# A vision-transformer tower on one core: the second layer of its last stage computed as three products of rounded parts

**Profiler page.** How to read it: one execution, slowest core, us unless ns; L and a number is a source line. 1 busy time by engine, 2 the same in 40 slices (tenths; PEclk the granted TensorE clock), 3 DMA queues, 4 the chain that set the end, 5 groups by cost and what they waited for, 6 DMA issues and landing times. The chain is left out here.

```text
span 1128.1 us, 28217 instructions
## 1 busy us (share of the span) xinstructions
PE 1075.9 (95%) x10569; PEld 906.9 (80%) x10569; DVE 746.4 (66%) x1589; ACT 591.1 (52%) x1070; POOL 497.6 (44%) x703
## 2 busy tenths in 40 slices
PE   8999999899998999998999988987999989999997
PEld 8988898588886889876777767655888878999997
DVE  4667676488885787755777766853888854455533
ACT  0333233378784555645777755754788843322331
POOL 3456655377774322116766641211777741111110
PEclk9999999999999999999999998999999999999999
DMA  9642331133331111100000004761233212222321
GB/s 283 167 166 99 139 124 57 43 86 101 93 93 43 44 56 32 52 29 1 3 3 2 3 3 150 236 216 34 73 107 108 75 44 72 72 58 57 82 62 43
DMA packets 101197, 90.57 MB, mean 80 GB/s; under 512 B 20439, under 2 KB 94746, under 8 KB 100060
## 3 DMA queue, kind: packets, MB, share of 16 engines
q1 hardware_dynamic: 101084, 89.03, 26.3%
HBM read 54.27 MB, written 34.74 MB: 79 GB/s over the span
## 5 line engine op out<-in xcount | busy, mean ns | idle before, releaser
L539 POOL TENSOR_TENSOR patch_hT_low<-patch_hT,patch_hT_high 128x512 fp32r<-128x512 f32 x48 | 65.6, 1386 | 12.8 <-DVE patch_hT_high L588 12.5
L224 PE MATMUL last_ps_f<-weights_fc,last_hT 128*128 128x192 f32 x384 | 67.0, 328 | 0.8 <-ACT last_hT L1996 0.8
L224 PE MATMUL patch_ps_patch<-front_patch_w,patch_raw 128*128 128x192 f32 x384 | 65.1, 326 | 2.7 <-DMA patch_raw<-in_patches 2.7
L224 PEld LDWEIGHTS patch_ps_patch<-front_patch_w,patch_raw 128*128 128x128 f32 x384 | 62.5, 190 | 3.6 <-issue 1.7
L224 PEld LDWEIGHTS last_ps_f<-weights_fc,last_hT 128*128 128x128 f32 x384 | 62.2, 190 | 2.6 <-ACT last_hT L1996 1.7
L1996 ACT ACTIVATE last_hT<-last_ps_h,weights_ffn_shift 128x512 f32<-128x512 f32 x48 | 33.1, 689 | 58.9 <-PE last_ps_h L277 58.9
L2024 POOL TENSOR_TENSOR last_rstd<-last_vare,last_power 128x4 f32<-128x4 f32 x8 | 8.1, 1014 | 122.6 <-DVE last_vare L2057 122.6
L512 ACT ACTIVATE patch_hT<-patch_ps_h,weights_ff_b 128x512 f32<-128x512 f32 x48 | 33.1, 690 | 54.2 <-PE patch_ps_h L277 48.3
L920 POOL TENSOR_TENSOR ffn_probs<-ffn_probs,ffn_rtotal 128x768 f32<-128x768 f32 x32 | 47.1, 1473 | 26.8 <-DVE ffn_rtotal L980 26.8
L920 POOL TENSOR_TENSOR tok_probs<-tok_probs,tok_rtotal 128x768 f32<-128x768 f32 x32 | 47.1, 1473 | 26.6 <-DVE tok_rtotal L980 26.5
L1478 POOL TENSOR_TENSOR mlp_x2b<-weights_group_x,weights_ff_b 128x192 f32<-128x192 f32 x32 | 19.1, 602 | 83.5 <-DVE mlp_h L1534 83.4
(11 more groups left out here) (327 smaller groups left out, 3374.5 us busy)
## 6 DMA issues: line engine op xcount, KB each, us to landing
patch_raw<-in_patches SPq DMA_DIRECT2D x8, 1536.0 KB, 8.5
scratch_y<-front_yT SPq DMA_DIRECT2D x16, 384.0 KB, 3.2
weights_part_xs<-scratch_y SPq DMA_DIRECT2D x16, 384.0 KB, 3.5
scratch_zn<-router_znT SPq DMA_DIRECT2D x16, 384.0 KB, 3.8
weights_part_xs<-scratch_zn SPq DMA_DIRECT2D x16, 384.0 KB, 3.5
ffn_res<-scratch_zb SPq DMA_DIRECT2D x16, 200.0 KB, 2.9
scratch_x<-patch_x SPq DMA_DIRECT2D x8, 384.0 KB, 4.2
tok_res<-scratch_x SPq DMA_DIRECT2D x16, 192.0 KB, 2.6
```

The lines of the kernel that those rows point to most:

```text
L224: last = pe.matmul(out, a, b, start=(n == 0), stop=(n == len(lhs) - 1))
L539: pool.tensor_tensor(hT_low[:, k, :], hT[:, k % HRING, :], hT_high[:, k, :].bitcast(F32), ALU.subtract).then_inc(h_low, 1)
```

**Old kernel.**

| what | value |
|---|---|
| median of 3 timed runs | 1141.55 us |
| the profiled execution's own time | 1130.14 us |
| its span in the profile | 1128.1 us |
| TensorE products (PE) busy, whole span | 1075.9 us, 95% |
| VectorE (DVE) busy | 746.4 us, 66% |
| ScalarE (ACT) busy | 591.1 us, 52% |
| GpSimd (POOL) busy | 497.6 us, 44% |
| PE / DVE / ACT busy of the 20 us from 1040 to 1060 us | 20.00 / 9.61 / 7.37 us |
| second layer of the last stage, fp32, 128x192 | 384 records, 67.0 us |
| GpSimd subtraction into fp32r, 128x512, in the patch stage | 1386 ns mean |
| VectorE addition out of PSUM, 128x192, in the last stage | 353 ns mean |
| VectorE normalising of one tile (L2061), 1022 to 1060 us | 757 ns mean |
| the same at the start of the stage, four tiles | 1.25 us |

**Reference program.**

```python
xf = _ln(h, ln2_g, ln2_b)
ff = _gelu(xf @ fc1_w.T + fc1_b) @ fc2_w.T + fc2_b      # 192 -> 768 -> 192
out = h + bits[:, :, 1:2] * ff
down = jnp.einsum('bnd,krd->bknr', out, lra_down)       # 192 -> 3 x 64
up = jnp.einsum('bknr,kdr->bknd', down, lra_up)
out = out + jnp.einsum('bknd,bnk->bnd', up, one_hot(indices, 3))
```

**Patch.** Each hidden chunk is rounded to fp32r by ScalarE right behind its Gelu (`hT_high`), and VectorE computes the rest (`hT_low`). The weights are split once, at the start of the stage: ScalarE rounds, GpSimd subtracts (`fc2_pair`, high and low side by side). Each tile then takes six products of 384 columns (high with both parts of the weights) and behind them six of 192 columns (low with the high weights), and VectorE adds two halves of the bank instead of one. VectorE's statistics of the next group are regrouped, and the rests stand between them.

```diff
@@ -1861,6 +1861,9 @@
         xn = mem.sb("xn", [P, TILES, DIM])
         xT = mem.sb("xT", [P, 3, GROUP], F32R)
         hT = mem.sb("hT", [P, KM, GROUP])
+        hT_high = mem.sb("hT_high", [P, KM, GROUP], F32R)
+        hT_low = mem.sb("hT_low", [P, KM, GROUP], F32R)
+        fc2_pair = mem.sb("fc2_pair", [P, KM, 2, DIM], F32R)
         ffb = mem.sb("ffb", [P, 2, DIM])
         out = mem.sb("out", [P, TILES, DIM])
         outT = mem.sb("outT", [HALF, 2, GROUP])
@@ -1882,8 +1885,10 @@
         xt_high = mem.sem("xt_high")
         xt_ready = mem.sem("xt_ready")
         hidden, gelued = mem.sem("hidden"), mem.sem("gelued")
+        fc2_high, fc2_split = mem.sem("fc2_high"), mem.sem("fc2_split")
+        h_high, h_low = mem.sem("h_high"), mem.sem("h_low")
         summed = mem.sem("summed")
-        biased = mem.sem("biased")
+        half_biased, biased = mem.sem("half_biased"), mem.sem("biased")
         out_ready = mem.sem("out_ready")
         o_turned, ot_ready = mem.sem("o_turned"), mem.sem("ot_ready")
         downed, down_ready = mem.sem("downed"), mem.sem("down_ready")
@@ -1928,8 +1933,17 @@
 
                 def second(i, t):
                     wait(pe, biased, TILES * (i - 2) + t - 1)
-                    layer(pe, ps_f[t % 2][:, 0:DIM], [hT[:, k, span(t, P)] for k in range(KM)],
-                          [w["fc2"][:, k, :] for k in range(KM)]).then_inc(summed, 1)
+                    for k in range(KM):
+                        if t == 0:
+                            wait(pe, h_high, KM * (i - 2) + k + 1)
+                        pe.matmul(ps_f[t % 2][:, 0:2 * DIM], hT_high[:, k, span(t, P)],
+                                  fc2_pair[:, k, :, :].rearrange("p a n -> p (a n)"), start=(k == 0), stop=False)
+                    for k in range(KM):
+                        if t == 0:
+                            wait(pe, h_low, KM * (i - 2) + k + 1)
+                        last = pe.matmul(ps_f[t % 2][:, 0:DIM], hT_low[:, k, span(t, P)], fc2_pair[:, k, 0, :],
+                                         start=False, stop=(k == KM - 1))
+                    last.then_inc(summed, 1)
 
                 def turn(i, active):
                     if active(2):
@@ -1946,7 +1960,8 @@
                         wait(pe, xt_ready, 2 * (i - 1) if not isinstance(i, int) else 2 * min(i - 1, GROUPS))
                         transposes(out, ps_t, o_turned)
                     if active(2):
-                        wait(pe, gelued, KM * (i - 1))
+                        if isinstance(i, int) and i == 2:
+                            pe.wait_ge(fc2_split, 1)
                         second(i, 0)
                     if active(1):
                         wait(pe, normed, i)
@@ -1987,14 +2002,19 @@
             @block.scalar
             def _(act):
                 load_table(act, w, 5, ACT.Gelu)
+                act.activation(fc2_pair[:, :, 0, :], w["fc2"][:, :, :], ACT.Copy).then_inc(fc2_high, 1)
 
                 def turn(i, active):
                     if active(2):
                         for k in range(KM):
                             wait(act, hidden, KM * (i - 2) + k + 1)
-                            wait(act, summed, TILES * (i - 2))
+                            wait(act, h_low, KM * (i - 3) + k + 1)
                             act.activation(hT[:, k, :], ps_h[k % 2][:, :], ACT.Gelu,
                                            bias=w["ffn_shift"][:, FC1_COL + k:FC1_COL + k + 1]).then_inc(gelued, 1)
+                            if k == 0:
+                                wait(act, summed, TILES * (i - 2))
+                            act.wait_ge(gelued, KM * (i - 2) + k + 1)
+                            act.activation(hT_high[:, k, :], hT[:, k, :], ACT.Copy).then_inc(h_high, 1)
                     if active(3):
                         for c in range(2):
                             wait(act, o_turned, 2 * (i - 3) + c + 1)
@@ -2017,6 +2037,9 @@
             def _(pool):
                 pool.memset(power[:, :], -0.5).then_inc(const_set, 1)
                 pool.wait_ge(const_set, 1)
+                pool.wait_ge(fc2_high, 1)
+                pool.tensor_tensor(fc2_pair[:, :, 1, :], w["fc2"][:, :, :], fc2_pair[:, :, 0, :].bitcast(F32),
+                                   ALU.subtract).then_inc(fc2_split, 1)
 
                 def turn(i, active):
                     if active(1):
@@ -2032,10 +2055,16 @@
 
             @block.vector
             def _(dve):
+                def low(i, k):
+                    wait(dve, h_high, KM * (i - 2) + k + 1)
+                    dve.tensor_tensor(hT_low[:, k, :], hT[:, k, :], hT_high[:, k, :].bitcast(F32), ALU.subtract).then_inc(h_low, 1)
+
                 def add_bits(i, t):
                     n = TILES * (i - 2) + t + 1
                     wait(dve, summed, n)
-                    dve.tensor_tensor(ffb[:, t % 2, :], ps_f[t % 2][:, 0:DIM], w["fc2_b"][:, :], ALU.add).then_inc(biased, 1)
+                    dve.tensor_tensor(ffb[:, t % 2, :], ps_f[t % 2][:, DIM:2 * DIM], w["fc2_b"][:, :], ALU.add).then_inc(half_biased, 1)
+                    wait(dve, half_biased, n)
+                    dve.tensor_tensor(ffb[:, t % 2, :], ps_f[t % 2][:, 0:DIM], ffb[:, t % 2, :], ALU.add).then_inc(biased, 1)
                     wait(dve, biased, n)
                     if t == 0:
                         wait(dve, r_loaded, 32 * (i - 1))
@@ -2049,18 +2078,29 @@
                     if active(1):
                         wait(dve, h5_loaded, 16 * i)
                         for t in range(TILES):
-                            n = TILES * (i - 1) + t + 1
                             dve.bn_stats(stats[:, t, :], h5[:, t, :]).then_inc(counted, 1)
-                            dve.drain()
+                    if active(2):
+                        low(i, 0)
+                        low(i, 1)
+                    if active(1):
+                        dve.drain()
+                        for t in range(TILES):
                             dve.bn_aggr(mv[:, t, :], stats[:, t, :]).then_inc(measured, 1)
                         wait(dve, measured, TILES * i)
                         dve.tensor_scalar(vare[:, :], mv[:, :, 1], EPS, None, ALU.add).then_inc(varied, 1)
+                    if active(2):
+                        low(i, 2)
+                        low(i, 3)
+                    if active(1):
                         wait(dve, rooted, i)
                         wait(dve, turned, 2 * (i - 1))
                         for t in range(TILES):
                             last = dve.tensor_scalar(xn[:, t, :], h5[:, t, :], mv[:, t, 0:1], rstd[:, t:t + 1],
                                                      ALU.subtract, ALU.mult)
                         last.then_inc(normed, 1)
+                    if active(2):
+                        low(i, 4)
+                        low(i, 5)
                     if active(3):
                         wait(dve, s_loaded, 32 * (i - 2))
                         for t in range(TILES):
```

**Effect.** The edit cost 0.7% of the run time.

The changed kernel is slower. Its median is 1145.10 us (11 runs, 1141.63 to 1149.79) against 1138.62 us (11 runs, 1134.28 to 1142.11) for the kernel before on the same chip. The ratio is 1.007, with a 95% interval of 1.0048 to 1.0092; on 1138.62 us that is 8.0 us, 5.5 to 10.5.

The account below looks back on a forecast made before the run. The prediction took TensorE to bound the last stage's steady turns. It added about 9 us for the turns and 3.5 us for the start to 1141.55 us, giving about 1153.5 us, range 1145 to 1162.

Parts of the forecast that it names:

- Gain of the product form: Second-layer tiles in the last stage: 1.77 us each instead of 1.96, so 0.19 us a tile, 6 us for 32.
- a rival in the forecast: TensorE never waits for a rest, lows cost 0.09 us, start hides the subtraction: about 1134 us; faster by over 0.5%: 0.08.
- First layer slowed by ScalarE: First layer of each turn: ScalarE's Gelu and rounding step of about 1.40 us outlasts TensorE's chunk, stalling about 0.4 us.
- Tile 0 held by the last two rests: Second layer: last two rests stand behind the normalising, so tile 0 ends 11 to 11.6 us in; 1.0 to 1.6 lost.
- Second addition in the chain to the up-products: From the last tile to the up-products: VectorE's second addition (0.36 us) lengthens the chain, about 0.4 us more.
- Net of a turn: One steady turn of the last stage: losses less what the other three tiles give back, 0.85 to 1.5 us slower.
- Net of the stage's turns: All turns of the last stage together: about 9 us slower.
- Start: Stage start: GpSimd's reciprocal root stands behind table load, weights' rounding and a 3 us subtraction; about 3.5 us later, all on the path.

Follow-up runs that it names:

- Four further kernels with this start: The changed kernel without rests, without rounding instructions, with the addition ahead of the root, or with the last two rests ahead of normalising: ratios 1.0031, 1.0037, 1.0113, 1.0123.

**Why the prediction was right in direction, and what it mis-sized.**

The changed kernel took 1145.1 us and the kernel before 1138.6, a ratio of 1.0070 (1.0048 to 1.0092). The words used here: a rest (`hT_low`) is what rounding takes off a hidden chunk of 512 tokens, tile 0 is the first 128 tokens of a group of 512, the normalising prepares the next group, and the six turns are those from the second first layer to the eighth, the only ones that hold work of every kind.

The main cause of the slowdown is that TensorE, which had next to no gaps in these turns, now waits in each for VectorE. Before TensorE can leave tile 0 of the second layer, VectorE has six rests of 0.69 us to make, each of which waits for a rounding on ScalarE, and the last two stand behind the four normalisings, which take 2.77 us beside an addition on GpSimd and 1.25 alone. With the rests left out, a turn fell from 24.29 to 22.99 us (23.02 before the change) and the stretch of six turns from 145.4 to 137.7 us; with ScalarE's roundings left out and the rests kept, the stretch fell to 139.2. The rests alone are not enough: in the first turn, which has no addition, and in the turn that has no normalising, TensorE never waited for a rest. No run takes the addition out of the six turns, so what its part is there isn't measured. The second cause is the start of the stage: with GpSimd's subtraction of the weights put behind the first normalising, the stage became 5.1 us shorter. The change's own gain, measured at 0.71 us a turn on tiles 1 to 3, is smaller than the 1.30 us that the rests cost.

Point by point:

- **Gain of the product form** (three cheap products in place of one fp32 product). Forecast 0.19 us a tile. Measured 0.71 us for three tiles, 0.24 each. Slightly under-sized: a tile with all high products first takes 1.72 us and was put at 1.77. The low products, one behind another, cost 0.11 us each (0.65 for six); a rival in the forecast had put them at 0.09, which no run shows.
- **First layer slowed by ScalarE.** Forecast 0.4 us, from a step of 1.40 us. Measured 0.47 us, but the step is only 1.24 us, and the last rounding ends 9.3 us after the first layer's start, not 9.9. The step was mis-sized by adding a 0.69 us Gelu and a 0.63 us rounding with gaps; in the trace the next instruction starts 0.09 us before the rounding ends. With the roundings left out a turn took 0.97 us less, 0.31 of it in the first layer and 0.67 in tile 0.
- **Tile 0 held by the last two rests.** Forecast: its second layer ends 11 to 11.6 us after the first layer's start, against 10. Measured 11.65 against 10.05, up to the transposes behind tile 0, just above the forecast span. The mechanism holds, with GpSimd's addition beside the normalising as part of it. One implication does not: the text pointed at the two rests standing behind the normalising. With the two put ahead of it, the turn took 24.33 us. What the turn shows is that VectorE's work and the time that GpSimd shuts it out count together, in either order.
- **Second addition in the chain to the up-products.** VectorE adds two halves of the bank where it added one. Forecast 0.4 us, measured 0.39 (2.61 to 3.00).
- **Net of a turn.** Forecast 0.85 to 1.5 us, measured 1.27.
- **Net of the stage's turns.** This is the step that was mis-sized: about 9 us, as if nearly all turns behaved alike. Only six do, and they gave 7.2. The first turn became 0.6 us shorter and the last, with no group to normalise, was unchanged: 6.6 us in all.
- **Start.** Forecast 3.5 us, from GpSimd's reciprocal root standing behind the subtraction of the weights. Measured 4.4 in the two traces: the root stands 2.7 us later, and the remaining 1.6 are the granted clock, which fell to 0.52 and 0.62 after 4.3 us without a product. The forecast had the wait too long and no clock in it, so that the sum comes near by two errors of opposite sign. Four further kernels with this start took 12.7 to 14.1 us to the first layer, so the 4.4 is near the lower end of 4.3 to 5.7.

The terms sum to 12.5 us in the forecast and to 11.0 in the traces; the timed ratio says 8.0 (5.5 to 10.5). The forecast's own sum is slightly off: 1141.55 + 9 + 3.5 is 1154.05 us, not 1153.5. The measured 1145.1 us lies in the forecast range, 1145 to 1162, by only 0.1 us, and 8.95 us under that sum: 4.5 us for the change, 2.9 us because the kernel before itself had a median of 1138.6 us in these runs and not 1141.55, and 1.5 us because the two medians differ by 6.5 us where the ratio says 8.0. That it lies inside is in part luck. The last 0.5 us or more between the traces and the timed interval stays open. One profiled execution on each side is little where stages of the same code differ by 5 us between executions.

That VectorE and GpSimd shut each other out is shown by this case's runs: four normalisings take 1.25 us alone, 2.77 beside a 2.02 us addition and 3.53 behind a 2.61 us subtraction that began 0.06 us earlier; an instruction of VectorE's that takes 0.17 us alone (`vare`) took 1.83 when an addition of 1.86 us had just begun; and a root takes 1.42 us, not 1.01, when a rest had begun first. The Trainium skill, "SBUF — State Buffer", section "Who interferes with whom", states the rule: the two share a port pair under an exclusive lock, taken by a VectorE instruction in a two-port mode, or with two SBUF inputs against a GpSimd instruction that reads SBUF, and whichever issues first blocks the other. By that rule the normalisings, the rests and `vare` all belong to the contending kind, and the trace agrees, in both directions.

The granted clock fell to 0.52, about 1.2 GHz, after 4.3 us without a product in the changed kernel, and to 0.50 after 3.2 us with the weights split behind the root; with them split behind the normalising, where TensorE was without a product for 0.95 us, it stayed at 1.00, and 24 warm-up products took 2.84 us and not 4.00. The Trainium skill, "TensorE: Matmul & The Clock Gate", section "What's actually happening", describes an idle TensorE falling back to 1.2 GHz until it has been busy again; the trace agrees.

**What to carry to other kernels.**

When a TensorE-bound stage is given a cheaper product that needs extra operands, compare what a turn saves (here 0.7 us) with the latest moment at which the other engines have the operands of the first tile ready; average load misleads, since VectorE was busy about half of the time in this stage before. A collision that cost nothing before the change (normalisings of 2.79 us beside the addition) can become the limit once work is put behind it. Count GpSimd's work as VectorE's time where instructions of the kinds seen here run side by side, and place one-off GpSimd work behind VectorE's critical instruction, not ahead of it and not beside it. Swapping two items of a chain that TensorE needs complete won nothing here, and cost 1.0 us in the first turn.

**What the runs showed of the hardware that was not expected.**

A VectorE instruction that touches four elements in each partition can be held for nearly the whole of a GpSimd instruction: 1.83 us for 0.17 us of work. TensorE's granted clock fell to its lower level after gaps of 2.0, 3.2 and 4.3 us without a product, and how long it stayed there differed between executions of the same start: 24 warm-up products took 3.51 to 4.92 us, and 2.84 at full clock. Two ScalarE instructions that depend on each other cost about a step of 1.24 us for busy times of 0.67 and 0.63 us, less than their sum, as the following Gelu starts before the rounding ends.
